# A graph and mixture-of-experts layer on one core: tiles of nodes taken from the last to the first

**Profile.** How to read it: one execution, slowest core, us unless ns; L and a number is a source line. 1 busy time by engine, 2 the same in 40 slices (tenths; PEclk the granted TensorE clock), 3 DMA queues, 4 the chain that set the end, 5 groups by cost and what they waited for, 6 DMA issues and landing times.

```text
span 1365.0 us, 27888 instructions
## 1 busy us (share of the span) xinstructions
PE 1252.3 (92%) x6699; PEld 957.7 (70%) x6700; DVE 959.4 (70%) x3410; ACT 626.9 (46%) x1373; POOL 349.4 (26%) x336
## 2 busy tenths in 40 slices
PE   2125889999999999999999999999999999999997
PEld 2114667777777777777777777777777777777775
DVE  8635567777777777777777777777777777777763
ACT  2335445555555444444444444444444444444431
POOL 7644432222322222122112211221122112211100
PEclk9996789999999999999999999999999999999999
DMA  4312222222222222222222322222222222222100
GB/s 145 88 39 67 68 64 81 69 66 74 70 85 68 67 74 82 75 66 83 73 76 67 82 73 75 67 82 73 74 68 82 74 75 67 81 74 76 61 17 17
DMA packets 73028, 97.74 MB, mean 72 GB/s; under 512 B 29477, under 2 KB 39668, under 8 KB 72894
## 3 DMA queue, kind: packets, MB, share of 16 engines
q1 hardware_dynamic: 58120, 50.80, 13.3%
q0 software_dynamic: 14176, 45.64, 11.0%
q10 hardware_dynamic: 598, 0.07, 0.0%
HBM read 75.95 MB, written 20.60 MB: 71 GB/s over the span
## 4 chain that ended last, share of the span: by engine, by line
PE 87%; DVE 5%; issue 3%; ACT 2%; DMA 1%; POOL 1%; POOLq 0%; DVEq 0%; ACTq 0%; SPq 0%
PE h_ps L743 19%; PE z_ps L661 10%; PE z_ps L662 10%; PE z_ps L663 10%; PE t_ps L684 7%; PE y_ps L661 6%; PE y_ps L662 5%; PE y_ps L663 5%; PE m_ps L673 3%; PE r_ps L737 3%; PE h_ps L753 2%; PE y_ps L716 2%; DVE in_node L790 1%; PE r_ps L761 1%; ACT msg_hi L559 1%
## 5 line engine op out<-in xcount | busy, mean ns | idle before, releaser
L473 POOL TENSOR_TENSOR msg_lo<-msg,msg_hi 128x512 f16<-128x512 f32 x116 | 134.0, 1157 | 880.3 <-ACT msg_hi L559 880.2
L443 POOL DMA_INDIRECT in_node<-in_x,edge x158 | 159.7, 1011 | 41.4 <-issue 38.8
L661 PE MATMUL y_ps<-w_hi,ht_hi 128*128 128x512 f32 x316 | 133.4, 422 | 0.0
L661 PE MATMUL z_ps<-wg_hi,xt_hi 128*128 128x512 f32 x316 | 132.7, 420 | 0.1
L860 DVE BATCH_NORM_STATS2 stat_e<-in_node 128x6 f32<-128x512 f32 x174 | 111.9, 682 | 25.0 <-DMA in_node<-in_x,edge_further 22.2
L661 PE MATMUL z_ps<-wg_hi,mt_hi 128*128 128x512 f32 x316 | 125.6, 398 | 0.1
L662 PE MATMUL z_ps<-wg_lo,xt_hi 128*128 128x512 f32 x316 | 125.7, 398 | 0.0
L662 PE MATMUL z_ps<-wg_lo,mt_hi 128*128 128x512 f32 x316 | 125.3, 396 | 0.0
L663 PE MATMUL z_ps<-wg_hi,xt_lo 128*128 128x512 f32 x316 | 125.1, 396 | 0.0
L662 PE MATMUL y_ps<-w_lo,ht_hi 128*128 128x512 f32 x316 | 125.1, 396 | 0.0
L663 PE MATMUL z_ps<-wg_hi,mt_lo 128*128 128x512 f32 x316 | 124.9, 395 | 0.0
(11 more groups left out here) (152 smaller groups left out, 2756.0 us busy)
## 6 DMA issues: line engine op xcount, KB each, us to landing
x_in<-in_x SPq DMA_DIRECT2D x78, 256.0 KB, 2.6
out<-o_sb SPq DMA_DIRECT2D x78, 256.0 KB, 2.1
rdeg<-deg_rows SPq DMA_DIRECT2D x79, 64.5 KB, 2.9
in_node<-in_x,edge POOLq DMA_INDIRECT x158, 3.6
w_stage<-in_w_gnn SPq DMA_DIRECT2D x2, 1024.0 KB, 8.0
w_stage<-in_w SPq DMA_DIRECT2D x2, 1024.0 KB, 5.0
edge<-edge_list SPq DMA_DIRECT2D x79, 2.0 KB, 1.8
in_node<-in_x,edge_further POOLq DMA_INDIRECT x16, 3.5
```

Of the source, the lines that this page charges most:

```text
L443: pool.indirect_dma_start(out=raw[:, slot, a, :], out_offset=None, in_=x[:, :], in_offset=bass.IndirectOffsetOnAxis(ap=edges[:, a, 0:1], a ...
L473: pool.tensor_tensor(msg_lo[:, a, :], msg[:, a, :], msg_hi[:, a, :], op=ALU.subtract).then_inc(s_mlo, 1)
L661: nc.tensor.matmul(bank[:, :], hi[:, c, :], w_hi[:, w_from + c, :], start=start and c == 0, stop=False)
```

**Old kernel.**

- time, median of 3 runs: 1367.95 us (1366.52 to 1370.78)
- span of the profiled execution: 1365.0 us
- granted TensorE clock, mean: 0.983
- TensorE matmul busy (PE): 1252.3 us, 92%
- VectorE busy (DVE): 959.4 us, 70%
- ScalarE busy (ACT): 626.9 us, 46%
- GpSimd busy (POOL): 349.4 us, 26%
- chain that ended last: PE 87%, DVE 5%, issue 3%, ACT 2%

**Reference program.**

```
dst = minimum((10000 * uniform(...) ** 2).astype(int32), 9999); src, dst sorted by dst
xn  = layernorm(x)
agg = segment_sum(xn[src], dst) / maximum(deg, 1)
x   = x + relu(concat([xn, agg]) @ w.T)
xf  = layernorm(x)
p   = softmax(xf @ Wr + br); cw = p where among the 2 largest of 8, else 0
x   = x + sum over 8 experts of cw[e] * (relu(xf @ W1[e] + b1[e]) @ W2[e] + b2[e])
```

**Patch.** Position p of the pipeline takes node tile 78 - p instead of tile p. Every address and every look into the plan goes by `node_tile`; buffers, semaphores and periods still go by position. The short tile of 16 nodes is now the first, so the first buffer of `x_in` is zeroed ahead of its load, and three waits of the store and load queue become waits with a semaphore increment of their own.

```
+        def node_tile(k, c):
+            return TILES - 1 - c if isinstance(k, int) else (TILES - 1 - c) - UNROLL * k
+
         def rows_of(k, c):
-            return P if not isinstance(k, int) or c < TILES - 1 else TAIL
+            return P if not isinstance(k, int) or c > 0 else TAIL
...
-                sync.dma_start(x_in[0:n, c % 4, :], x[bass.ds(tile_of(k, c) * P, n), :]).then_inc(s_x[c % 4], 16)
+                sync.dma_start(x_in[0:n, c % 4, :], x[bass.ds(node_tile(k, c) * P, n), :]).then_inc(s_x[c % 4], 16)
...
             def load_edges(k, c):
-                t = tile_of(k, c)
+                t = node_tile(k, c)
...
+            sync.wait_ge(s_zero, 1)
             for t in range(4):
                 load_x(0, t)
...
-                    at_least(sync, s_mthi, u + 1)
+                    wait_apart(sync, (s_mthi, u + 1))
                     load_edges(k, c + 4)
                     if cur:
-                        sync.wait_ge(s_x1, u + 1)
+                        wait_apart(sync, (s_x1, u + 1))
...
-                    sync.wait_ge(s_out, u)
-                    sync.dma_start(out[bass.ds((u - 1) * P, n), :], o_sb[0:n, (c - 1) % 2, :]).then_inc(s_st[(c - 1) % 2], 16)
+                    wait_apart(sync, (s_out, u))
+                    sync.dma_start(out[bass.ds(node_tile(k, c - 1) * P, n), :], o_sb[0:n, (c - 1) % 2, :]).then_inc(s_st[(c - 1) % 2], 16)
...
-                    items = pool.value_load(plan[0:1, 1, bass.ds(v, 1)], min_val=1, max_val=ALL_ITEMS)
+                    items = pool.value_load(plan[0:1, 1, bass.ds(node_tile(k, c + 2), 1)], min_val=1, max_val=ALL_ITEMS)
...
-                            load_further(v, 1, j + ITEMS)
+                            load_further(node_tile(k, c + 2), 1, j + ITEMS)
...
-                    items = pe.value_load(plan[0:1, 1, bass.ds(v, 1)], min_val=1, max_val=ALL_ITEMS)
+                    items = pe.value_load(plan[0:1, 1, bass.ds(node_tile(k, c + 2), 1)], min_val=1, max_val=ALL_ITEMS)
...
+            dve.memset(x_in[:, 0, :], 0.0).then_inc(s_zero, 1)
             dve.wait_ge(s_const, 17)
```

More of the change, by code:

```diff
@@ L204, in moe_gnn_kernel @@
         s_pre = sem("vector_setup")
+        s_zero = sem("first_rows_zeroed")
         s_block = sem("one_hot_blocks")
@@ L452, in _, with load_further @@
                 pool.reg_mov(register, 0)
-            def load_further(v, which, place):
-                start = pool.value_load(plan[0:1, 0, bass.ds(v, 1)], min_val=0, max_val=E)
+            def load_further(tile, which, place):
+                start = pool.value_load(plan[0:1, 0, bass.ds(tile, 1)], min_val=0, max_val=E)
                 row = pool.snap(nc.s_assert_within(start + place * P, min_val=0, max_val=E,
@@ L506, in period @@
                     w = tile_of(k, c + 3)
-                    items = pool.value_load(plan[0:1, 1, bass.ds(w, 1)], min_val=1, max_val=ALL_ITEMS)
+                    items = pool.value_load(plan[0:1, 1, bass.ds(node_tile(k, c + 3), 1)], min_val=1, max_val=ALL_ITEMS)
                     with pool.If(items > ITEMS):
-                        load_further(w, 0, ITEMS)
+                        load_further(node_tile(k, c + 3), 0, ITEMS)
                         gather_further(0)
                         with pool.If(items > 2 * ITEMS):
-                            load_further(w, 1, 2 * ITEMS)
+                            load_further(node_tile(k, c + 3), 1, 2 * ITEMS)
                             gather_further(1)
@@ L580, in period @@
                 if nx2:
-                    items = act.value_load(plan[0:1, 1, bass.ds(v, 1)], min_val=1, max_val=ALL_ITEMS)
+                    items = act.value_load(plan[0:1, 1, bass.ds(node_tile(k, c + 2), 1)], min_val=1, max_val=ALL_ITEMS)
                 if prev:
@@ L953, in period @@
                 if nx2:
-                    items = dve.value_load(plan[0:1, 1, bass.ds(v, 1)], min_val=1, max_val=ALL_ITEMS)
+                    items = dve.value_load(plan[0:1, 1, bass.ds(node_tile(k, c + 2), 1)], min_val=1, max_val=ALL_ITEMS)
                 if nx1:
```

**Outcome.** Faster: a run takes 0.71% less time than it did.

| | before | after |
|---|---|---|
| time, median | 1368.56 us (4 runs) | 1358.80 us (4 runs, 1358.34 to 1359.85) |
| ratio to before | | 0.9929, 95% interval 0.9914 to 0.9943 |
| span of the profiled execution | 1365.0 us | 1357.0 us |
| TensorE busy | 1252.3 us | 1251.4 us |
| TensorE idle (span less busy) | 112.7 us | 105.6 us |

The change made the kernel 0.7% faster, where 0.3% slower was forecast as the likeliest case; the time lies inside the stated range. The profiled execution of before was the fastest of its runs (1366.5 us), so the two profiles differ by 8.0 us and the medians by 9.8 us.

The account below looks back on a forecast made before the run. TensorE was taken as never standing still from about 200 us until the last periods, so only the ends change: 46 plus 6 against 47.3 us, 5 us more, plus 0 to 8 us for the clock; predicted 1372 us, range 1355 to 1388 us.

Parts of the forecast that it names:

- the stated range: Whole kernel: 1355 to 1388 us for 8 times in 10, around a predicted 1372 us.
- The waits come back at the end: End of the pipeline: four tiles of two trips stall TensorE 17 us, tile 0 29 us, together 46 us.
- The front loses only the 47.3 us behind the first message, and gains 6 us of new waits: Front: TensorE's 47.3 us of waits behind the first message go; single messages add 6 us of new waits.
- The clock, 0 to 8 us slower forecast: TensorE's clock: the filling keeps most of its loss and each end stall may bring one more, 0 to 8 us.
- The strongest way to the other side: End: full-pipeline work covers much more of tile 0's trips, saving about 15 us for 1353 us; faster had chance 0.26.
- The forecast's own terms: Whole kernel: 46 us behind and 6 us in front against 47.3 us before, 5 us more; clock 0 to 8 us.

**Why the kernel became faster where slower was forecast.**

The main cause: in the first two positions of the pipeline the heavy tiles (tiles 0 to 4, with more than two items each) kept TensorE waiting longer than behind them. Behind these positions the five cost about 45 us of waits for messages, at the end (45.0 us) as in the sixth to tenth positions (44.8 us); in front, with the first message, they cost 54.3 us. The light tiles that took their place in front waited 1.8 us. So TensorE's waits for messages fell from 54.3 to 46.9 us, and its idle time in all from 112.7 to 105.6 us. The first messages gave 5.2 us of it and tiles 1 to 4 gave 4.9 us, while tile 0's later trips took 2.5 us back. With five light tiles first, then the heavy ones, and light ones to the end, the waits were 47.4 us and the time 1360.71 us, near the 1358.80 us of the whole change.

- **The waits come back at the end, 46 us forecast.** This held: 45.0 us, of them 30.1 us for tile 0 (29 forecast) and 14.9 us for the four tiles of two trips (17 forecast). Tile 0's trips 3 to 5 wait 9.91, 9.92 and 5.28 us, within 0.2 us of what they waited in front.
- **The front loses only the 47.3 us behind the first message, and gains 6 us of new waits.** This is the step that failed. The idle time until the pipeline is full fell by 51.9 us (from 103.0 to 51.1 us), not by 41.3. With 51.9 us in their place, the 46 us at the end would have given 6 us less instead of 5 us more. Four sizes were wrong or left out:
  - The wait for the first message, 7.0 us, was taken as part of the setup. It belonged to the heavy tile: GpSimd loaded the edges and issued the gather for its third trip before it made the first message. With a light tile first the wait was 1.6 us. With tile 0 alone moved to the end, so that tile 1 comes first and only its second trip is gathered ahead of its first message, it was 1.60 us too, so the third trip's gather made the difference.
  - The new waits for single messages came to 0.2 us, not 6: they were done while TensorE ran the first graph product.
  - A wait of 4.1 us for the second normalisation in the first full period, left out of the sum, fell to 1.5 us (another 1.1 us came at the end of the kernel).
  - Against that, the wait for the first normalised rows rose from 24.0 to 26.9 us.
- **Tile 0's move by itself.** Its later waits grew by 2.5 us (27.6 to 30.1) and its first wait fell by 5.4 us, a net of 2.9 us. A kernel in rising order whose third gather alone was put behind the first two messages won the same: ratio 0.9976 (0.9966 to 0.9986), 3.0 us in the profile. By its timeline 2.84 us of that came from one small VectorE instruction of trip 2, which GpSimd's subtractions no longer held up.
- **Tiles 1 to 4.** They waited 19.8 us before and 14.9 us after. Tile 1, in the second position, had 8.9 us of it. With tile 0 left first and only the others in falling order, the kernel took 1359.89 us (ratio 0.9928), as much as the whole change brought in the medians (in the profiles 5.9 against 8.0 us); with tile 0 alone moved to the end it took 1364.15 us (ratio 0.9964), since then tile 2 came into the second position and waited 10.1 us there instead of 2.8. So the two moves don't add up.
- **The clock, 0 to 8 us slower forecast.** It cost nothing against before. The mean granted clock did fall from 0.983 to 0.974, with 0.50 in the 20 us at tile 0's trips, but TensorE was busy there for 2.07 us only, so little was left to slow down. Total busy time went from 1252.3 to 1251.4 us: the slow stretch of before (0.85 over 136 us in front) was traded for one at the end (0.81 over 170 us).
- **The strongest way to the other side was that full work covers tile 0's trips.** The time went to that side, but not by that way: tile 0's waits didn't shrink at the end. Trips 3 to 5 follow one another within a period, and TensorE found next to nothing to do between them: it was busy for 2.07 us from 1280 to 1300 us.
- **The rest of the change, taken together, plays no part.** With every tile cut to one item, the two orders took 1277.35 and 1277.18 us.
- **The sum.** The forecast's own terms, 5 us and 0 to 8 us on 1368 us, give 1373 to 1381 us; the stated 1372 us lies just below them, and the forecast names no term for the difference.

What stays open: the medians differ by 9.8 us and the profiles by 8.0 us, and with tile 0 left first by 10.2 and 5.9 us. The profile of before was taken on its fastest run, that with tile 0 left first on the slowest of its four (1360.74 us); no profile of another run shows where the rest lies. Nor does a run separate, for a tile of two trips in the second position, the pipeline that isn't full from the heavy tile ahead of it.

**What to carry to other kernels.**

When work of uneven size runs through a software pipeline, the first positions should be light: there a long item can delay its own first result by its prefetches and leaves little for the engines to overlap with. Behind the filling, the place of a heavy item mattered little here, since its serial chain set its price. Before the waits ahead of a pipeline's first result are booked as setup, the queue of the engine that makes that result should be read: what stands ahead of it may belong to the item and not to the setup.

**What the runs showed of the hardware.**

A VectorE instruction on 128x2 elements took 3.00 us instead of 0.16 us while GpSimd subtracted two messages: it ended at 63.39 us and the pair of subtractions at 63.36 us. With tile 0 first and the others falling it was the same: 3.00 us, with ends at 64.39 and 64.36 us. With the subtractions done earlier it took 0.16 us, also while GpSimd issued a gather (58.59 to 60.94 us). The Trainium skill, "SBUF — State Buffer", section "Who interferes with whom", says that a VectorE instruction with two inputs in SBUF contends with a GpSimd instruction that reads SBUF, and that the order of issue decides which of them is blocked. The trace agrees that one of them is held up: this instruction reads `mv` and `scale`, and it ended only behind both subtractions. By the records it came first, as its own begins 0.7 us before theirs; GpSimd's spans are rough, and no run here settles which of them issued first.

The mean granted clock was no measure of the time: it was 0.989 with tile 0 first and the others falling (1359.89 us), 0.974 after the whole change (1358.80 us) and 0.983 before (1368.56 us).
